# An SSM convolution with a gated MLP and LoRA: the work ahead of the main loop in another order

## The chip, the cores and the metric

The kernel runs on one core of one Trainium2 chip. The metric is the device time of one execution in microseconds (us). The kernel before has a median of 1063.24 us over three runs (1063.15 to 1065.22).

The core's engines run side by side and meet only at semaphores: PE (TensorE, matrix products and transposes), DVE (VectorE), ACT (ScalarE), POOL (GpSimd) and SP (SyncE, which issues the transfers). Each works through its own list in order, so an instruction that waits holds everything behind it on that engine.

## The reference

The input x is 128 x 32 x 512, batch by channel by position, in fp32. Two layers follow each other, each added to its input.

The first is a diagonal state-space layer, a long convolution by channel:

```python
dtA = (-exp(log_A_real) + 1j * A_imag) * exp(log_dt)[:, None]      # 32 channels x 64 states
Cs  = C * (exp(dtA) - 1) / A
K   = 2 * einsum('hn,hnl->hl', Cs, exp(dtA[:, :, None] * arange(512))).real
u_m = x * (arange(512) < length[:, None])
x   = x + (causal_convolution(u_m, K) + u_m * D[:, None]) * mask
```

The second is a gated MLP from 512 to 1376 features and back, with LoRA adapters of rank 16, one of 16 chosen by each batch row's index:

```python
gate = x @ W_gate.T + 0.5 * (x @ A_gate[i].T) @ B_gate[i].T        # up likewise
act  = silu(gate) * up
x    = x + act @ W_down.T + 0.5 * (act @ A_down[i].T) @ B_down[i].T
```

All products are in fp32. The kernel writes each as three products of halves (high by high, low by high, high by low, L1423 to L1425), so every operand is first split into a rounded high part (by ACT as a rule) and the rest (by DVE).

## The kernel before

**The main loop.** The batch of 128 rows stands on the partitions; eight tiles of four channels follow each other, 512 tokens each for the MLP. A tile runs over eleven chunks of the 1376 features. During a tile the next tile's convolutions are made, and all weights stay in SBUF. The diff doesn't touch this loop.

**The prelude** is all that must be there before the first tile can start, and it ends with `first_weights` (L1616), the first products of x with the gate weights. Behind it come the low-rank parts of the first chunk and then the loop.

At its start come the coefficients of the convolution kernel. ACT makes exponentials and sines, DVE reduces the angles of the sines, and POOL's function `coefficients` turns the parameters `prm` (32 channels on the partitions, 64 states a slot) into `pack`, by small dependent steps that each wait for the one before (`pool_step`). PE transposes `pack` (L1405), DVE puts it into `g_fac`, PE multiplies it with the waves in `trig` (L1415), the sums go through `k_sb` into DRAM as `kernel_rows`, and from there SP loads the Toeplitz tiles `toep` (L570), one for each channel.

All the rest stands in one list of steps, `self.plan`, which PE, ACT and DVE each walk, picking their share of every step:

- W n: one chunk of the MLP weights, PE's 13 transposes into the `down` banks (L1397) in four kinds (gate, up, down, LoRA A of down), then copies into `wg_all` and `wd_all`. The chunks are loaded by SP into `stage`, which holds two of them: the load of one waits until the chunk two before it is transposed. Chunks 0 and 1 stand ahead of the plan; `w[0]` to `w[8]` are chunks 2 to 10, called W2 to W10 below.
- O m: the LoRA B matrices of gate, up and down (m = 0, 1, 2) cast on ACT and split on DVE into `order`.
- B n: eighteen jobs of four transposes each (L1376), of `order` into one PSUM bank; one copy takes the bank to `b`, by DVE for even n and by ACT for odd n. B0 to B7 belong to gate, B8 to B15 to up, B16 and B17 (wider) to down. The bank of a job is `self.b_bank[n % 4]`.
- A m: the transposes of LoRA A (L1366). K: the kernel sums moved. F: PE waits until all copies of A and B are done.
- V j: DVE's masking of u, channel j. U j: PE's transposes of it (L1440) and its split, `uT_hi` by ACT and `uT_lo` by DVE (L1133). T j: the Toeplitz tile split, `th` by ACT and `tl` by DVE (L1138). C j: the convolution, twelve matmuls. D j: DVE's mask and residual. X j: the transposes and the split of the result, `xT`.
- R: each engine waits until everything is prepared.

Behind the plan PE makes `lora_in` (the product of `xT` with LoRA A, L1423 to L1425 in `ring<-xT,a`), while ACT and DVE split the first gate weights (`split_gate`, `wgs_hi` and `wgs_lo`). The banks named `ring` are taken in turn by U, C, X and what follows; `td` and `down` are others. Jobs of `order` stand on banks that the ring also uses.

The Toeplitz tiles of channels 0 and 1 are asked for as soon as the kernel rows are stored; those of channels 2 and 3 behind the loads of chunk 7 (`if fc == 7`, L603), each waiting for a free `toep` buffer.

Of the kernel before, what the change touches and what calls it, by code (L numbers as in the profile page):

```python
# [11 lines left out]
ALU = mybir.AluOpType  # L12
# [33 lines left out]
EARLY = 2  # L46
SLOTS = 2 * KINDS
# [27 lines left out]
class Shared:  # L75
# [78 lines left out]
    def gpsimd(self, pool):  # L154
# [27 lines left out]
        pool.iota(self.pos[:, :], [[1, L]], base=0, channel_multiplier=0,  # L182
                  allow_small_or_imprecise_dtypes=True).then_inc(sem("consts"), 1)
# [58 lines left out]
class Variant:  # L242
# [14 lines left out]
    def __init__(self, nc, ctx, sem, args, common, groups, ht, stacked):  # L257
# [123 lines left out]
        if stacked:  # L381
            def blocks(first, n):
# [30 lines left out]
        self.CONSTS = 11  # L413
        self.PADDED = 4
# [93 lines left out]
    def stacked_jobs(self):  # L508

        jobs = []  # L510
        for m in range(2):
            for o in range(2):
                order = self.order[m][o][:, :, :, :].bitcast(F32)
                for g in range(RANK // 4):

                    bank = self.b_bank[len(jobs) % 4]
# [4 lines left out]
        for o in range(2):  # L521
            bank = self.b_bank[len(jobs) % 4]
# [16 lines left out]
    def sync(self, sp):  # L539
# [47 lines left out]
        sp.wait_ge(sem("padded"), self.PADDED)  # L587
# [63 lines left out]
    def gpsimd(self, pool):  # L651
        sem = self.sem
        pool.memset(self.wg_all[:, 0, :], 0.0).then_inc(sem("padded"), 1)
        pool.memset(self.wd_all[:, 0, :], 0.0).then_inc(sem("padded"), 1)
        pool.memset(self.g_fac[:, :, :], 0.0).then_inc(sem("padded"), 1)
        pool.memset(self.zeros[:, :], 0.0).then_inc(sem("padded"), 1)
# [4 lines left out]
        self.coefficients(pool)  # L661
# [18 lines left out]
    def coefficients(self, pool):  # L680
# [16 lines left out]
        z, by_c, by_c_turned, n, by_a, by_a_turned, s_re, s_im = 11, 14, 16, 18, 20, 22, 24, 25  # L697
        ea, a_re, twice, mag1, squares, inv = 2, 3, 4, 8, 11, 13
# [1007 lines left out]
```

## Time and profile before

| what | value |
|---|---|
| median of the runs | 1063.24 us |
| the profiled execution, its own time | 1064.53 us |
| its span | 1062.7 us |
| PE busy | 1032.8 us (97%) |
| DVE, ACT, POOL busy | 49%, 39%, 7% of the span |
| the chain that ended last | PE 91%, DVE 1%, the rest unnamed or under 1% |

Here is the page's view of the span in 40 slices of 26.6 us (a digit is the busy share of a slice in tenths), the two rows of PE and of POOL:

```profile
PE   5779999999999999999999999999999999999997
...
POOL 7200000010000000010000100000000100000000
```

PE is short of work only in the first three slices, and those hold the prelude. All readings of the section after the next are from the first 100 us.

### The profile page before, as it was taken

The page shows a single profiled execution, that of the slowest core. Times are in us where ns is not written, and L with a number is a line of the kernel's source. Part 1 is how long each engine was busy: PE and PEld are TensorE (multiplying, and loading weights), DVE is VectorE, ACT ScalarE, POOL GpSimd, SP SyncE. Part 2 cuts the span into 40 slices and gives each one's busy share as a digit, 9 for nine tenths or more (in the row PEclk, how much of TensorE's full clock was granted, in tenths as well). Part 3 has the DMA queues.
Part 4 walks back from the last instruction along what each step waited for, and adds up shares of the span by engine and source line. Part 5 has one row for each costly group of instructions (what it writes and reads, how often), then busy time and mean ns, then how long its engine had stood idle before and what let it go on. Part 6 is the DMA issues. An engine that isn't in the chain of part 4 may idle for free.

```text
span 1062.7 us, 12977 instructions
## 1 busy us (share of the span) xinstructions
PE 1032.8 (97%) x4837; PEld 857.2 (81%) x4837; DVE 519.8 (49%) x711; ACT 411.6 (39%) x611; POOL 72.9 (7%) x89
## 2 busy tenths in 40 slices
PE   5779999999999999999999999999999999999997
PEld 4777888888888888888888888888888888888886
DVE  6675444544437344464445444373444644454333
ACT  4646332533335323353235333353233532344231
POOL 7200000010000000010000100000000100000000
PEclk9999999999999999999999999999999999999999
DMA  7540000020002010020000200020100200000001
GB/s 213 167 135 1 20 21 1 1 79 20 20 0 79 0 39 0 0 79 20 20 0 0 79 20 20 0 79 0 39 0 0 79 20 20 0 0 40 1 1 42
DMA packets 23360, 35.94 MB, mean 34 GB/s; under 512 B 4236, under 2 KB 11208, under 8 KB 22312
## 3 DMA queue, kind: packets, MB, share of 16 engines
q1 hardware_dynamic: 23336, 35.64, 10.8%
q8 instruction: 13, 0.21, 0.1%
q14 instruction: 11, 0.09, 0.0%
HBM read 27.16 MB, written 8.47 MB: 34 GB/s over the span
## 4 chain that ended last, share of the span: by engine, by line
PE 91%; DVE 1%; ACT 0%; issue 0%; ACTq 0%; DVEq 0%
PE ring L1425 17%; PE ring L1424 17%; PE ring L1423 17%; PE ring L1489 8%; PE down L1425 7%; PE down L1424 7%; PE down L1423 7%; PE td L1424 2%; PE td L1425 2%; PE td L1423 2%; PE down L1544 1%; PE ring L1440 1%; PE ring L1453 1%; DVE wgs_lo L1119 0%; DVE resid L1253 0%
## 5 line engine op out<-in xcount | busy, mean ns | idle before, releaser
L1423 PE MATMUL ring<-xT_hi,wgs_hi 128*128 128x512 f32 x704 | 277.6, 394 | 1.1 <-DVE silu L1247 0.6
L1425 PE MATMUL ring<-xT_hi,wgs_lo 128*128 128x512 f32 x704 | 275.8, 392 | 0.0
L1424 PE MATMUL ring<-xT_lo,wgs_hi 128*128 128x512 f32 x704 | 274.7, 390 | 0.0
L1247 DVE TENSOR_TENSOR silu<-silu,ring 128x512 f32<-128x512 f32 (+1 forms) x88 | 60.4, 687 | 264.0 <-PE ring L1489 258.8
L1423 PEld LDWEIGHTS ring<-xT_hi,wgs_hi 128*128 128x128 f32 x704 | 132.3, 188 | 29.6 <-DVE silu L1247 1.1
L1425 PEld LDWEIGHTS ring<-xT_hi,wgs_lo 128*128 128x128 f32 x704 | 132.2, 188 | 28.4
L1424 PEld LDWEIGHTS ring<-xT_lo,wgs_hi 128*128 128x128 f32 x704 | 132.3, 188 | 27.7
L893 ACT CAST act_hi<-silu 128x512 fp32r<-128x512 f32 (+1 forms) x88 | 54.7, 622 | 255.9 <-DVE silu L1247 255.9
L1423 PE MATMUL down<-wds_hi,act_hi 128*128 128x512 f32 (+1 forms) x352 | 137.6, 391 | 0.0
L1425 PE MATMUL down<-wds_hi,act_lo 128*128 128x512 f32 (+1 forms) x352 | 137.2, 390 | 0.0
L1424 PE MATMUL down<-wds_lo,act_hi 128*128 128x512 f32 (+1 forms) x352 | 137.1, 389 | 0.0
L1119 DVE TENSOR_TENSOR wgs_lo<-wg_all,wgs_hi 128x1024 fp32r<-128x1024 f32 x88 | 107.6, 1224 | 26.9 <-ACT wgs_hi L809 26.6
L887 ACT ACTIVATE silu<-ring 128x512 f32<-128x512 f32 (+1 forms) x88 | 52.7, 599 | 144.6 <-PE ring L1489 142.2
L677 POOL TENSOR_TENSOR u_mask<-x_in,len_mask 128x512 f32<-128x512 f32 x28 | 45.0, 1616 | 807.0 <-DMA x_in<-in_x 807.0
L809 ACT CAST wgs_hi<-wg_all 128x1024 fp32r<-128x1024 f32 x88 | 92.2, 1049 | 0.9 <-ACT wg_all L782 0.9
L1270 DVE TENSOR_TENSOR act_lo<-silu,act_hi 128x512 fp32r<-128x512 f32 (+1 forms) x88 | 60.9, 691 | 55.0 <-ACT act_hi L893 55.0
L1124 DVE TENSOR_TENSOR wds_lo<-wd_all,wds_hi 128x640 fp32r<-128x640 f32 x88 | 75.9, 863 | 16.1 <-ACT wds_hi L815 16.1
L815 ACT CAST wds_hi<-wd_all 128x640 fp32r<-128x640 f32 x88 | 64.0, 727 | 37.5 <-PE down L1425 37.3
L1424 PEld LDWEIGHTS down<-wds_lo,act_hi 128*128 128x128 f32 (+1 forms) x352 | 66.1, 188 | 14.1
L1423 PEld LDWEIGHTS down<-wds_hi,act_hi 128*128 128x128 f32 (+1 forms) x352 | 66.1, 188 | 14.1
L1425 PEld LDWEIGHTS down<-wds_hi,act_lo 128*128 128x128 f32 (+1 forms) x352 | 66.1, 188 | 13.8
L1489 PE MATMUL ring<-low_lo,b 128*128 128x512 f32 (+1 forms) x176 | 69.8, 397 | 0.0
(197 smaller groups left out, 1154.7 us busy)
## 6 DMA issues: line engine op xcount, KB each, us to landing
toep<-kernel_rows SPq DMA_DIRECT2D x32, 256.0 KB, 4.0
x_in<-in_x SPq DMA_DIRECT2D x28, 256.0 KB, 3.0
out_x<-resid SPq DMA_DIRECT2D x7, 1024.0 KB, 4.5
stage<-in_L_cond_W_gate SPq DMA_DIRECT2D x10, 256.0 KB, 4.5
stage<-in_L_cond_W_up SPq DMA_DIRECT2D x10, 256.0 KB, 4.8
stage<-in_L_cond_W_down SPq DMA_DIRECT2D x10, 256.0 KB, 5.1
resid<-in_x SPq DMA_DIRECT2D x1, 1024.0 KB, 7.8
out_x<-resid SPq DMA_DIRECT2D x4, 256.0 KB, 2.8
```

The source lines that it names most:

```text
L809: act.copy(self.wgs_hi[:, fc % 2, :], self.wg_all[:, fc, :]).then_inc(sem("wg_hi"), 1)
L815: act.copy(self.wds_hi[:, fc % 2, :], self.wd_all[:, fc, :]).then_inc(sem("wd_hi"), 1)
L887: act.activation(self.silu[0:rows, :], self.bank(t, ("g", fc))[0:rows, 0:self.tok], ACT.Silu)\
L893: act.copy(self.act_hi[0:rows, fc % 2, :], self.silu[0:rows, :]).then_inc(sem("act_hi"), 1)
L1119: dve.tensor_tensor(self.wgs_lo[:, fc % 2, :], self.wg_all[:, fc, :], self.wgs_hi[:, fc % 2, :].bitcast(F32), ALU.subtract).then_inc(sem(" ...
L1124: dve.tensor_tensor(self.wds_lo[:, fc % 2, :], self.wd_all[:, fc, :], self.wds_hi[:, fc % 2, :].bitcast(F32), ALU.subtract).then_inc(sem(" ...
L1247: dve.tensor_tensor(silu, silu, self.bank(t, ("u", fc))[0:features(fc)[1], 0:tok], ALU.mult)\
L1270: dve.tensor_tensor(self.act_lo[0:rows, fc % 2, :], self.silu[0:rows, :], self.act_hi[0:rows, fc % 2, :].bitcast(F32), ALU.subtract).then_ ...
L1423: pe.matmul(out, lh, rh, start=start, stop=False)
L1424: pe.matmul(out, lh, rl, start=False, stop=False)
L1425: return pe.matmul(out, ll, rh, start=False, stop=stop)
L1489: last = pe.matmul(bank[0:n, :], self.b[m][o][:, first:first + n], low[:, 0, :], start=False, stop=o == 1, skip_group_check=fc == 0)
```

## The change

It touches the prelude alone.

- **POOL.** Three coefficient steps move from `coefficients` into the part of the program ahead of the branch on `apart` (in `Shared.gpsimd`). Five steps that reduce an angle move from DVE to POOL. The memsets, of which `g_fac` is halved, stand behind these five; the iota `pos` and the placing of D (`d_at`) move behind the coefficients. The factor 2 and the reciprocal are multiplied in earlier (`scaled`); the count of steps behind the sine stays near what it was.
- **The plan.** The order step is split into O (ACT's cast) and P (DVE's split). V 0 and V 1 stand behind W2, U 0 and U 1 behind B 3. Only W3 is left between B 7 and the first convolution. B 0 to B 7 still use four banks in turn, starting with those of the kernel sums; B 8 to B 17 all use one bank (`td`) and stand one by one, each with a wait for the copy of the one before, among the convolutions and the chunks W4 to W10. F waits for the first eight jobs only.
- **Weights.** `split_gate` for the first product moves from behind the plan to a step S ahead of W10. PE's wait for everything (R) moves behind `first_weights`.
- **Loads.** The Toeplitz tiles of channels 2 and 3 are asked for behind the loads of chunk 5, and the zeros of `kernel_rows` wait for their own memset alone.
- **ACT** moves the gate and up part of chunk 0 ahead of the last sine.

```diff
--- before.py
+++ after.py
...
-            self.b_bank = [banks[0], banks[1], banks[RING], banks[RING - 1]]
+            self.b_bank = [banks[RING], banks[RING - 1], banks[0], banks[1]]
...
-            self.plan = [("O", 0), ("K",)] + blocks(0, 2) + [w[0]] + blocks(2, 2) + [("O", 1), w[1]] + blocks(4, 4) + \
...
+            self.plan = [("O", 0), ("P", 0), ("K",)] + blocks(0, 2) + [w[0], ("V", 0), ("V", 1)] + blocks(2, 2) + \
...
-                    bank = self.b_bank[len(jobs) % 4]
+                    bank = self.b_bank[len(jobs) % 4 if len(jobs) < SHARED_B else 0]
...
-            if fc == 7:
+            if fc == (EARLY + 3 if self.stacked else 7):
                 for j in range(nx, ht):
                     load_toep(0, j, j)
...
+        done[0] = SUMMED
+        pool.wait_ge(sem("rate_step"), 1)
+        angle = pack[:, 0, 0:N]
+        step(pool.tensor_scalar(prm[:, near, :], angle, ROUND, None, ALU.add))
+        step(pool.tensor_scalar(prm[:, near, :], prm[:, near, :], ROUND, None, ALU.subtract))
+        step(pool.tensor_tensor(prm[:, 6, :], prm[:, near, :], angle, ALU.subtract))
+        step(pool.tensor_scalar(prm[:, whole, :], prm[:, 6, :], 0.25, 0.25, ALU.is_gt, ALU.subtract))
+        step(pool.tensor_tensor(prm[:, 7, :], prm[:, 6, :], prm[:, whole, :], ALU.subtract))
+        assert done[0] == ANGLES_E
+        pool.memset(self.zeros[:, :], 0.0).then_inc(sem("zeroed"), 1)
+        pool.memset(self.g_fac[:, :, NA:], 0.0).then_inc(sem("padded"), 1)
...
-        angle_e = prm[:, 6, :]
-        reduced(angle_e, pack[:, 0, 0:N], prm[:, 5, :], None)
-        step(dve.tensor_scalar(prm[:, 4, :], angle_e, 0.25, 0.25, ALU.is_gt, ALU.subtract))
-        step(dve.tensor_tensor(prm[:, 7, :], angle_e, prm[:, 4, :], ALU.subtract))
...
+            if n in (2, 3):
+                pe.wait_ge(sem("dve_step"), ANGLES_B)
+            if n in (6, 7):
+                pe.wait_ge(sem("ring_free"), n - 5)
+            if n < SHARED_B:
+                wait(pe, sem(f"b_moved{n % 2}"), n // 2 - 1)
+            elif n == SHARED_B:
+                pe.wait_ge(sem("ab_lo"), 1)
+            else:
+                pe.wait_ge(sem(f"b_moved{(n - 1) % 2}"), (n + 1) // 2)
...
         lora_in(-1)
         first_weights(0)
+        if self.stacked:
+            self.prepared(pe)
```

The new plan from the last job ahead of the first convolution on reads so (`conv(j)` is C j, D j; `blocks(n, 1)` is B n; w[2] is W4):

```python
                [("O", 2), ("A", 0), ("A", 1), w[1], ("P", 2), ("V", 2), ("F",), ("T", 0), ("T", 1)] + \
                conv(0) + blocks(8, 1) + [("U", 2), w[2], ("V", 3)] + blocks(9, 1) + [("T", 2)] + \
                conv(1) + blocks(10, 1) + [("X", 0), ("U", 3), w[3]] + blocks(11, 1) + [("T", 3)] + \
                conv(2) + blocks(12, 1) + [("X", 1), w[4]] + blocks(13, 1) + \
                conv(3) + blocks(14, 1) + [("X", 2), w[5]] + blocks(15, 1) + [("X", 3), w[6]] + blocks(16, 1) + \
                [w[7], ("S", 1), ("S", 0)] + blocks(17, 1) + [w[8], ("R",)]
```

The order of three engines shows where the instructions stand. First POOL behind its branch, before: four memsets, the placing of D, then the coefficient steps in `prm`.

```order
L1655 COMPARE_AND_BRANCH
L653 MEMSET wg_all 128x1024
L654 MEMSET wd_all 128x640
L655 MEMSET g_fac_58 128x1024
L656 MEMSET zeros 32x128
L658 AFFINE_SELECT d_at<-d_all 128x32
L702 TENSOR_SCALAR prm<-prm 32x64
L703 TENSOR_TENSOR prm<-prm 32x128
L704 TENSOR_TENSOR prm<-prm 32x64
L708 TENSOR_TENSOR prm<-prm 32x128
```

And POOL at the same place now: L702 to L704 have become L186 to L190 ahead of the branch, L715 to L719 are the angle steps that DVE had.

```order
L190 TENSOR_TENSOR prm<-prm 32x64
L1691 TENSOR_LOAD apart
L1691 ISA x2
L1692 COMPARE_AND_BRANCH
L715 TENSOR_SCALAR prm<-pack 32x64
L716 TENSOR_SCALAR prm<-prm 32x64
L717 TENSOR_TENSOR prm<-prm,pack 32x64
L718 TENSOR_SCALAR prm<-prm 32x64
L719 TENSOR_TENSOR prm<-prm 32x64
L721 MEMSET zeros 32x128
L722 MEMSET g_fac_58 128x32x16
```

The placing of D has left this stretch. Next DVE in the middle of the prelude, before, up to the first convolution's result (L1148): the masks of u (L1304) follow the copies of fourteen jobs, and the splits of u and of the tile alternate.

```order
L1304 TENSOR_TENSOR x_mid<-resid,len_mask 128x512 x2
L1029 CAST bd_1<-ring 128x4x128
L1024 TENSOR_TENSOR a_lo<-td,a_hi 128x4x64
L1024 TENSOR_TENSOR a_lo<-ring,a_hi 128x4x64
L1105 COPY wd_all<-down 128x512
L1104 COPY wd_all<-down 128x32
L1105 COPY wd_all<-down 128x80
L1133 TENSOR_TENSOR uT_lo_63<-ring,uT_hi_62 128x512
L1138 TENSOR_TENSOR tl_65<-toep,th_64 128x512
L1133 TENSOR_TENSOR uT_lo_63<-ring,uT_hi_62 128x512
L1138 TENSOR_TENSOR tl_65<-toep,th_64 128x512
L1148 TENSOR_TENSOR x_mid<-ring,len_mask 128x512
```

DVE now, from the splits of u (now L1154) to those of the tiles (now L1159):

```order
L1154 TENSOR_TENSOR uT_lo_63<-ring,uT_hi_62 128x512 x2
L1053 CAST b_1<-td 128x4x86
L1058 TENSOR_TENSOR order_1<-stage_b_1,order_1 86x16x16
L1060 TENSOR_TENSOR order_1<-stage_b_1,order_1 86x16x64
L1053 CAST b_1<-ring 128x4x86
L1048 TENSOR_TENSOR a_lo<-td,a_hi 128x4x64
L1048 TENSOR_TENSOR a_lo<-ring,a_hi 128x4x64
L1126 COPY wd_all<-down 128x512
L1125 COPY wd_all<-down 128x32
L1126 COPY wd_all<-down 128x80
L1058 TENSOR_TENSOR order_1<-stage_bd,order_1 128x4x16
L1060 TENSOR_TENSOR order_1<-stage_bd,order_1 128x4x64
```

Behind these stand one mask of u and both splits of the tiles, then the first convolution's result. Last PE ahead of its first convolution, before: the last four jobs of up and the two wide ones of down (L1376), A (L1366), W6 and the transposes of u for two channels.

```order
L1376 MATMUL ring<-ident,order_1 128x86 x8
L1376 MATMUL td<-ident,order_1 128x86 x4
L1376 MATMUL ring<-ident,order_1 128x86 x4
L1376 MATMUL ring<-ident,order_1 128x128 x8
L1366 MATMUL td<-ident,stage_a 128x80 x4
L1366 MATMUL ring<-ident,stage_a 128x80 x4
L1397 MATMUL down<-ident,stage 128x128 x12
L1397 MATMUL down<-ident,stage 128x80
L1440 MATMUL ring<-ident,x_mid 128x128 x8
L1423 MATMUL ring<-th_64,uT_hi_62 128x512
```

And PE now, from the end of the first convolution (its last three matmuls, now L1458 to L1460) to the next: a job (now L1411), the transposes of u for channel 2 (now L1475), W4 (now L1432), a job.

```order
L1458 MATMUL ring<-th_64,uT_hi_62 128x128
L1459 MATMUL ring<-tl_65,uT_hi_62 128x128
L1460 MATMUL ring<-th_64,uT_lo_63 128x128
L1411 MATMUL td<-ident,order_1 128x86 x4
L1475 MATMUL ring<-ident,x_mid 128x128 x4
L1432 MATMUL down<-ident,stage 128x128 x12
L1432 MATMUL down<-ident,stage 128x80
L1411 MATMUL td<-ident,order_1 128x86 x4
L1458 MATMUL ring<-th_64,uT_hi_62 128x512
```

Ten jobs and three chunks (W4 to W6) have thus left the place ahead of the first convolution and stand behind it.

## Rows read from the trace of the kernel before

**Rows 1.** Stretches: us, busy us (instructions) by engine, PE's granted clock, DMA share, GB/s.
```profile
50.00:51.00 1.00, 1.00 (x3) 0.81 (x3) 0.75 (x2) 0.00 (x0) 0.00 (x0) 0.50 0.26 88
...
90.00:100.00 10.00, 10.00 (x45) 8.16 (x44) 5.29 (x6) 3.89 (x6) 0.00 (x0) 1.00 0.01 2
```
**Rows 2.** Timeline of PE, prelude: start us, us, instruction, [idle before it <-releaser].
```profile
21.37 0.42 PE L1405 MATMUL td<-ident,pack 32*128 32x32 f32 x2 [0.57 <-POOL pack L726]
...
27.81 1.35 PE L1376 MATMUL ring<-ident,order 86*128 86x86 f32 x8
...
28.96 1.64 PE L1397 MATMUL down<-ident,stage 128*128 128x128 f32 x13
...
30.43 0.46 PE L1376 MATMUL td<-ident,order 86*128 86x86 f32 x4
...
31.03 1.55 PE L1397 MATMUL down<-ident,stage 128*128 128x128 f32 x13
...
49.70 0.77 PE L1423 MATMUL ring<-th,uT_hi 128*128 128x512 f32 x1 [1.65 <-DVE tl L1138]
...
53.03 0.28 PE L1425 MATMUL ring<-th,uT_lo 128*128 128x128 f32 x1
...
67.25 0.48 PE L1423 MATMUL ring<-th,uT_hi 128*128 128x512 f32 x1
...
69.21 1.57 PE L1397 MATMUL down<-ident,stage 128*128 128x128 f32 x13
...
74.32 0.47 PE L1423 MATMUL ring<-xT_hi,a_hi 128*128 128x512 f32 x1 [1.29 <-issue]
...
77.84 0.50 PE L1423 MATMUL ring<-xT_hi,wgs_hi 128*128 128x512 f32 x1 [0.47 <-DVE wgs_lo L1119]
```
**Rows 3.** Timeline of POOL (GpSimd) behind the branch.
```profile
7.75 0.95 POOL L653 MEMSET wg_all<- 128x1024 f32 x1 [1.21 <-DVE apart L222]
...
9.26 0.99 POOL L655 MEMSET g_fac<- 128x1024 f32 x1
...
11.47 0.26 POOL L658 TENSOR_SCALAR_AFFINE_SELECT d_at<-d_all 128x32 f32<-128x32 f32 x1 [1.07 <-DMA d_all<-in_L_cond_D]
...
11.72 0.38 POOL L702 TENSOR_SCALAR prm<-prm 32x64 f32<-32x64 f32 x1
...
13.05 0.45 POOL L708 TENSOR_TENSOR prm<-prm 32x128 f32<-32x128 f32 x1
...
16.40 1.32 POOL L715 TENSOR_TENSOR prm<-prm 32x128 f32<-32x128 f32 x1
```
**Rows 4.** Timeline of DVE (VectorE), prelude.
```profile
16.12 1.28 DVE L1077 TENSOR_TENSOR trig<-trig,mags 128x1024 f32<-128x1024 f32 x1
...
28.06 0.69 DVE L1110 COPY k_sb<-td 128x512 f32<-128x512 f32 x1 [0.77 <-PE ring L1415]
...
33.31 0.42 DVE L1034 TENSOR_TENSOR order<-stage_b,order 86x256 fp32r<-86x256 f32 x1 [1.63 <-ACT order L926]
...
35.00 0.68 DVE L1105 COPY wd_all<-down 128x512 f32<-128x512 f32 x1
...
35.84 0.73 DVE L1029 CAST b<-ring 128x344 fp32r<-128x344 f32 x1
```
**Rows 5.** DMA: SP's issue of the first Toeplitz tiles, then transfers (count, KB, us to landing).
```profile
33.06 0.90 SPq L570 DMA_DIRECT2D toep<-kernel_rows  x2
...
toep<-kernel_rows SPq DMA_DIRECT2D x32, 256.0 KB, 4.0
...
x_in<-in_x SPq DMA_DIRECT2D x28, 256.0 KB, 3.0
...
stage<-in_L_cond_W_gate SPq DMA_DIRECT2D x10, 256.0 KB, 4.5
...
stage<-in_L_cond_W_down SPq DMA_DIRECT2D x10, 256.0 KB, 5.1
...
resid<-in_x SPq DMA_DIRECT2D x1, 1024.0 KB, 7.8
```

More of the change, by code:

```diff
@@ L46 @@
 EARLY = 2
+SHARED_B = 8
 SLOTS = 2 * KINDS
@@ L521, in stacked_jobs @@
         for o in range(2):
-            bank = self.b_bank[len(jobs) % 4]
+            bank = self.b_bank[0]
             order = self.order[2][o][:, :, :, :].bitcast(F32)
@@ L652, in gpsimd @@
         sem = self.sem
[L653 to L656, printed above, removed]
+        self.coefficients(pool)
+        pool.iota(self.shared.pos[:, :], [[1, L]], base=0, channel_multiplier=0,
+                  allow_small_or_imprecise_dtypes=True).then_inc(sem("pos_ready"), 1)
         pool.wait_ge(sem("d_in"), 16)
@@ L775, in scalar, with move @@
         prm = self.prm
-        def move(turn, n):
-            for kind in range(KINDS if turn < self.solo else 2):
+        def move(turn, n, kinds=None):
+            for kind in kinds or range(KINDS if turn < self.solo else 2):
                 act.wait_ge(sem("turned"), KINDS * turn + kind + 1)
@@ L800, in scalar @@
         act.wait_ge(sem("padded"), self.PADDED)
-        move(0, SHORT)
+        move(0, SHORT, (2, 3) if self.stacked else None)
         for fc in range(1, EARLY):
@@ L933, in scalar @@
                 self.scalar_stacked(act, *step)
+            elif step[0] == "S":
+                act.wait_ge(sem("b_turned"), 16)
+                split_gate(0, step[1])
             elif step[0] in "UTX":
                 ssm(0, -1, step)
-        split_gate(0, 1)
-        split_gate(0, 0)
+        if not self.stacked:
+            split_gate(0, 1)
+            split_gate(0, 0)
         low_high(-1)
@@ L1029, in vector_stacked @@
             dve.tensor_copy(target, bank).then_inc(sem("b_moved0"), 1)
-        elif step == "O":
+        elif step == "P":
             dve.wait_ge(sem(f"order_hi{n}"), 1)
@@ L1067, in vector @@
         assert done[0] == ANGLES_A
+        dve.wait_ge(sem("pool_step"), SUMMED)
+        step(dve.reciprocal(prm[:, 13, :], prm[:, 13, :]))
+        assert done[0] == INVERSE
         dve.wait_ge(sem("consts"), self.CONSTS)
@@ L1605, in tensor @@
                 for k in range(2):
-                    pe.wait_ge(sem(f"b_moved{k}"), self.B_JOBS // 2)
+                    pe.wait_ge(sem(f"b_moved{k}"), SHARED_B // 2)
             elif step[0] == "G":
                 self.tensor_groups(pe)
-            elif step[0] == "R":
+            elif step[0] == "R" and not self.stacked:
                 self.prepared(pe)
@@ L1613, in tensor @@
             elif step[0] in "UCX":
+                if self.stacked and step in (("U", 0), ("U", 1)):
+                    pe.wait_ge(sem(f"b_moved{step[1]}"), 2)
                 ssm(0, -1, step)
```

86 lines of the change are left out of this document (44 added, 42 removed).

## The prediction

> **What bounds the kernel now.** I read the stretches first. From 90 us on TensorE (PE) is busy without a gap, 10.00 of 10.00 us [rows 1], and so it stays to the end; nothing in that part is touched by the diff. What can move is the prelude ahead of it. There the row to look for is the first product of x with the gate weights, at 77.84 us [rows 2]: from it on PE follows a fixed list (that product, the low-rank parts, the first silu) until it is saturated. So the gain of the change is the number of us by which this product starts earlier, and no share of busy time tells it.
>
> Then I followed PE backwards through its timeline. Ahead of 77.84 stand a wait of 0.47 us for DVE's split of the weights and, at 74.32, one of 1.29 us behind all preparations [rows 2]. Ahead of these lie four convolutions, C0 at 49.70 to C3, with gaps between, and ahead of C0 all eighteen B jobs and five of the nine W blocks. C0 itself waited 1.65 us, for DVE's split of the Toeplitz tile [rows 2]. Its matmuls ran at the lower of PE's two clock levels: granted 0.50, which is 1.2 GHz [rows 1]. C0 took 3.6 us (49.70 to 53.03 + 0.28), C3 at 2.4 GHz 2.0 us (67.25 to 69.21) [rows 2]. The reader should see that before C0 PE is busy with jobs that the convolutions don't need, and after it PE waits for copies that jobs could have filled.
>
> **The change, term 1: the coefficients on Pool.** In before Pool's fourteen dependent steps begin at 13.05 and end at PE's transposes of pack at 21.37 [rows 2, 3], 8.3 us. Moved out of the time behind the branch (Pool's memset at 7.75 comes after it): three steps, 13.05 - 11.72 = 1.3 us, now run while Pool waits for the branch; the placing of D with its wait, 1.07 + 0.26 = 1.3 us; half of the memset of g_fac, 0.5 us [rows 3]. Added there: five angle steps in place of DVE's four, at the 0.44 us that one of the three costs, 2.2 us. The start of the fourteen becomes 13.05 - 1.3 - 1.3 - 0.5 + 2.2 = 12.2, and I add 0.3 because the branch's load can't begin before the third step is done: 12.5. The list is again fourteen steps (two doublings less, two scalings more). One of the fourteen took 1.32 us, where the row of the same shape at 13.05 took 0.45: it stood beside DVE's first product of sines and magnitudes, at 16.12, and the step beside the second was held likewise [rows 3, 4]. These products come earlier too, since DVE loses its angle steps, and still fall inside Pool's list, so I keep that stall. Pack is ready 0.5 us earlier. Bounds: 1.7 us more if both stalls go, and 4.4 us later if each of the five added steps stretches to 1.32.
>
> What would stretch them is DVE's reductions, which run at the same time but take one operand from PSUM. The Trainium skill (SBUF — State Buffer, section "Who interferes with whom") says that only the port pair that VectorE and GpSimd share causes contention and that it is an exclusive lock; section "SBUF: two separate sides" names as its holder on VectorE's side an operation in a two-port mode or with two SBUF inputs. By it the five steps aren't held and the sum stays as it is; the long row, beside a product of two SBUF operands, agrees. If any DVE operation held them, the 4.4 us above would be due, and the gain below would be zero.
>
> **Term 2: from the coefficients to C0.** The sums that end at 27.81 in before end at 27.3. B0 and B1 now use the two banks that hold those sums, so they wait for the copies out of them, which begin 0.25 us after PE has gone on and take 0.69 [rows 2, 4]: B0 at 28.4, 0.6 us later than before. A pair of B jobs takes 31.03 - 30.43 = 0.60 and a W block 30.43 - 28.96 = 1.47 us [rows 2]. W2 thus stands at 29.0, as it did. ACT's list up to the cast of the second order (copies of W2, B3) is unchanged, so this cast ends where DVE waited for it, at 33.3 [rows 4]. Now come the new rows: ACT's two casts of u (0.6 each), DVE's first split of u at 34.0, and from 34.6 on DVE has a queue of its own up to the split of the Toeplitz tile. It holds the second split of u 0.7, two casts of B 2 x 0.73, the order's two subtractions 1.7 (33.31 to 35.00), two splits of A 2 x 0.4 (half as wide as a copy of 0.69), W3's moves 0.84 (35.00 to 35.84), the third order (a third of the second's width) 0.5, the mask of u 0.7 and the split itself 0.7 [rows 4]. That is 7.4 us without overlap, and some 0.1 less for each of six instructions that don't depend on the one ahead: 6.8. C0 starts at 41.4, against 49.70: 8.3 us earlier. The tile has landed by then: in before it was asked for at 33.06, now no later, and such a load takes 4.0 us [rows 5]. PE has nothing to do in the last 3 us before C0.
>
> **Term 3: from C0 to the first product with weights.** In before 77.84 - 49.70 = 28.1 us. What PE has to do there now: C0 at the low clock 3.6 (a wait stands ahead of it as before), three convolutions at the high one 6.0, W4 to W10 at 1.47 each 10.3, eight B jobs 2.4, two of 512 columns 0.9 (by width, 0.30 x 128/86), two transposes of u and four of x at 0.45 (four of the thirteen pieces of a W block) 2.7, and the low-rank input product 3.0 (74.32 to 77.84, less the wait of 0.47) [rows 2]. Together 28.9. The two waits of 1.29 and 0.47 go, as the splits of the first weights now stand ahead of W10 on ACT and DVE.
>
> New waits: the ten late jobs share one bank. The next job needs the copy of the one before, behind the two DVE operations on the convolution's result: 0.3 + 2 x 0.69 + 0.73 = 2.4 us, and PE has W 1.47 + 0.45 + 0.30 = 2.2 to fill it. So 0.2 at four places, 0.8. And the loads at the end: those of W9 are issued as W7 leaves its buffers. Between the two lie 1.0 (rest of W7) + 0.3 + 0.45 + 1.47 + 0.45 = 3.7 us of PE's work, but a load lands 4.5 to 5.1 us after its issue [rows 5]. With 0.4 for the issue that is a wait of 1.2, and about 0.3 for each of the three pieces behind: 2.0; W10 the same with more cover, 0.5. Term 3 is 28.9 + 0.8 + 2.5 = 32.2, 4.1 us longer than before. Bounds: with loads as quick as x_in, 3.0, the 2.5 vanish; with 7.8 as the large one of x, three us more at W9 and as much at W10 [rows 5]. C0 at the high clock would take 1.6 off.
>
> **Sum.** 41.4 + 32.2 = 73.6 against 77.84: 4.2 us. The profiled execution took 1064.5 (a span of 1062.7 and 1.8 around it), so it would take 1060.3; the median of the runs is 1.3 lower, so I put the changed kernel's at 1063.24 - 4.2 = 1059.0.
>
> **Rivals.**
> R1, the clock stays low. If PE's new waits between jobs keep it at 1.2 GHz past C0, three convolutions cost 1.6 more each, 4.8, and the 0.8 of bank waits goes: 1063.0. For it: in before C0 was slow after a wait of only 1.65 us. Against it: no gap over 0.3 us follows C0 in the sum. The Trainium skill (TensorE: Matmul & The Clock Gate, "HAM oscillation — how this bites in real kernels") says that waits for data between bursts put PE back to its low clock, and each burst after starts cold. By it C0 is slow, as counted, and each wait at the tail's loads would be the next candidate. The row at 50 us agrees.
> R2, the loads at the tail. SP's queue now holds the two later Toeplitz tiles ahead of W6, no longer ahead of W8, and they wait for DVE's splits of the first two. If the loads of W9 and W10 land 1.5 us later each, 3 us go: 1062.0, no change. For it: 5.1 us of landing stand against 3.7 of cover, with nothing to spare. Against: both tiles are asked for 10 us before W8's loads.
> R3, slower: the one shared bank. If the W block isn't there to cover the copies (its load late, or ACT's odd jobs behind casts of x), each of the four convolutions pays the whole 2.4 - 0.3 and the two wide jobs as much: 6 x 2.1 = 12.6 more, 1071.6. From 0.7 us a job on (4.2 over six) the gain is gone. Against: the copies have an engine each, which the sum leaves mostly idle.
> R4, better: C0 at 2.4 GHz (1.6) and quick loads at the tail (2): 1055.4.
>
> **How the numbers follow.** The forecast, a gain of 3 to 6, gets 0.63; R4 0.13; R1 0.10; R2 0.08; R3 0.06. A measurement of this kernel tells about 0.2%, 2.1 us, from no change. Forecast, R4 and a little of R2 are faster: 0.77; R1 and most of R2 no change: 0.17; R3 slower: 0.06. Range: from R4's 1055.4 to 1062.3, between R2 and R1.
>
> **What would show it.** Pack's transposes at 20.9; C0 at 41.4 at clock 0.50, right behind DVE's split of the tile and with 3 us of idle PE ahead; later convolutions of 2.0 us; PE's waits for stage tiles only at W9 and W10; the first product with weights 4.2 us earlier with no wait of its own, and the distance from it to the saturated part unchanged. Wrong, if C0 starts after 44, if waits for the bank's copies sum to more than 2 us, or if the loads at W5 to W8 are waited for.

## The result

The changed kernel takes 1060.87 us, the median of ten runs (1058.16 to 1061.61), against 1063.66 for the kernel before in ten runs (1062.66 to 1065.22). By the ratio of the runs, 0.9967 with an interval of 0.9958 to 0.9976, it is 3.5 us faster (2.6 to 4.5); the two medians lie 2.8 apart.

| what | before | after |
|---|---|---|
| the profiled execution, its own time | 1064.53 us | 1060.67 us |
| its span | 1062.7 us | 1058.9 us |
| PE busy | 1032.8 us | 1032.4 us |
| DVE, ACT, POOL busy | 49%, 39%, 7% | 49%, 39%, 7% |
| first product with weights | 77.84 us | 72.70 us |
| PE behind the wait for the first silu | 88.32 us | 83.12 us |
| last work of DVE ends | 1058.70 us | 1053.75 us |

The timeline of PE in the changed kernel, the prelude (columns as in [rows 2], to which it answers): pack's transposes, W2, C0, a chunk and two jobs between convolutions, W9, W10, the first product with weights, and the product behind the silu.

```profile
20.49 0.42 PE L1440 MATMUL td<-ident,pack 32*128 32x32 f32 x2 [3.63 <-POOL pack L742]
...
29.12 2.90 PE L1432 MATMUL down<-ident,stage 128*128 128x128 f32 x13
...
42.31 0.74 PE L1458 MATMUL ring<-th,uT_hi 128*128 128x512 f32 x1 [3.03 <-DVE tl L1159]
...
46.56 1.54 PE L1432 MATMUL down<-ident,stage 128*128 128x128 f32 x13
48.23 0.49 PE L1411 MATMUL td<-ident,order 86*128 86x86 f32 x4
48.51 0.47 PE L1458 MATMUL ring<-th,uT_hi 128*128 128x512 f32 x1
...
50.46 0.48 PE L1411 MATMUL td<-ident,order 86*128 86x86 f32 x4
...
64.92 1.86 PE L1432 MATMUL down<-ident,stage 128*128 128x128 f32 x13
...
67.79 2.23 PE L1432 MATMUL down<-ident,stage 128*128 128x128 f32 x13 [0.35 <-DMA stage<-in_L_cond_W_gate]
...
72.70 0.39 PE L1458 MATMUL ring<-xT_hi,wgs_hi 128*128 128x512 f32 x1
...
83.12 0.51 PE L1458 MATMUL ring<-xT_hi,wgs_hi 128*128 128x512 f32 x1 [0.67 <-DVE silu L1268]
```

The reader should see three things. C0 starts 7.4 us earlier than in [rows 2], behind an idle of 3.03 us that DVE's split of the tile ends. From there to the first product pass 30.39 us with one small wait for a load. And W2 takes 2.90 us where it took 1.64 in [rows 2].

The last is a matter of the clock. Stretches of the changed kernel (columns as in [rows 1]):

```profile
20.00:25.00 5.00, 2.06 (x9) 1.93 (x10) 3.81 (x8) 0.00 (x0) 4.13 (x10) 0.50 1.05 337
25.00:30.00 5.00, 4.21 (x24) 3.92 (x23) 3.52 (x7) 1.22 (x2) 4.24 (x10) 0.50 0.09 17
30.00:35.00 5.00, 4.40 (x34) 4.06 (x32) 1.39 (x3) 4.35 (x10) 1.55 (x3) 0.79 0.69 178
```

PE idled 3.63 us ahead of pack. Within this idle its granted clock fell to 0.50, its lower level of 1.2 GHz, and stayed there until 32 us. In the kernel before this stretch ran at 1.00; there chunk 1 was transposed right ahead of pack, and PE idled 0.57 us. No step of the prediction had this.

POOL's list in the changed kernel, answering to [rows 3]: the first angle step, the first of the fourteen steps, and the two that were held.

```profile
7.86 0.37 POOL L715 TENSOR_SCALAR prm<-pack 32x64 f32<-32x64 f32 x1 [0.62 <-issue]
...
12.14 0.45 POOL L726 TENSOR_TENSOR prm<-prm 32x128 f32<-32x128 f32 x1
...
14.81 1.32 POOL L733 TENSOR_TENSOR prm<-c_raw,prm 32x128 f32<-32x128 f32 x1
16.21 1.18 POOL L734 TENSOR_TENSOR prm<-prm 32x64 f32<-32x64 f32 x1
```

The angle steps beside DVE's reductions take 0.31 to 0.43 each, so nothing holds them. The two long ones stand beside DVE's products of sines and magnitudes, as in the kernel before.

### The profile page after: what moved, and what is told of

It is laid out like the page before. It is cut to its first block, busy times and chain, and to the rows that moved or that the text cites. A ratio compares the mean times of both kernels' runs of the same rounds, so it can differ in the third digit from the quotient of the medians.

```text
span 1058.9 us, 12983 instructions
## 1 busy us (share of the span) xinstructions
PE 1032.4 (97%) x4837; PEld 857.1 (81%) x4837; DVE 517.4 (49%) x707; ACT 411.0 (39%) x611; POOL 71.8 (7%) x94
## 4 chain that ended last, share of the span: by engine, by line
PE 94%; DVE 2%; POOL 2%; ACT 1%; issue 1%; DMA 0%; POOLq 0%; DVEq 0%; ACTq 0%
PE ring L1460 18%; PE ring L1459 18%; PE ring L1458 18%; PE ring L1524 8%; PE down L1460 7%; PE down L1459 7%; PE down L1458 7%; PE td L1459 2%; PE td L1460 2%; PE td L1458 2%; PE ring L1488 1%; PE down L1579 1%; PE ring L1475 1%; PE down L1432 1%; DMA stage<-in_L_cond_W_down 0%
## 5 line engine op out<-in xcount | busy, mean ns | idle before, releaser
L1458 PE MATMUL ring<-xT_hi,wgs_hi 128*128 128x512 f32 x704 | 277.6, 394 | 0.7 <-DVE silu L1268 0.7
L1460 PE MATMUL ring<-xT_hi,wgs_lo 128*128 128x512 f32 x704 | 275.9, 392 | 0.0
L1458 PEld LDWEIGHTS ring<-xT_hi,wgs_hi 128*128 128x128 f32 x704 | 132.4, 188 | 28.7 <-DVE silu L1268 1.1
L1460 PEld LDWEIGHTS ring<-xT_hi,wgs_lo 128*128 128x128 f32 x704 | 132.2, 188 | 28.3
L1458 PE MATMUL down<-wds_hi,act_hi 128*128 128x512 f32 (+1 forms) x352 | 137.7, 391 | 0.0
L1460 PE MATMUL down<-wds_hi,act_lo 128*128 128x512 f32 (+1 forms) x352 | 137.2, 390 | 0.0
L1458 PEld LDWEIGHTS down<-wds_hi,act_hi 128*128 128x128 f32 (+1 forms) x352 | 66.2, 188 | 14.1
L1460 PEld LDWEIGHTS down<-wds_hi,act_lo 128*128 128x128 f32 (+1 forms) x352 | 66.1, 188 | 13.8
```

Of the source, the lines that this page charges most:

```text
L1458: pe.matmul(out, lh, rh, start=start, stop=False)
L1460: return pe.matmul(out, ll, rh, start=False, stop=stop)
```

## The experiments

Twelve runs follow; two of them repeat the two kernels without an edit. Ratios are to the kernel before, run on the same chip in the same rounds; at some 1064 us, 0.001 is 1.06 us.

**The coefficients alone.** The kernel before with everything new on POOL, ACT and DVE ahead of pack, and the old plan and loads.

```diff
-        self.CONSTS = 11
+        self.CONSTS = 10
...
-        pool.wait_ge(sem("dve_step"), ANGLES_B)
-        step(pool.tensor_scalar(prm[:, twice, :], prm[:, inv, :], 2.0, None, ALU.mult))
+        step(pool.tensor_scalar(pair(scaled), pair(scaled), 2.0, None, ALU.mult))
```

> Term 1 alone: the kernel before with the new order of coefficients (Pool's early steps, the angle steps on Pool, chunk 0 moved earlier on ACT), and the old plan. In the changed kernel pack is ready at 20.49 instead of 21.37, but PE's clock falls to 0.50 from 18.3 to 32 us, since PE idles 3.63 us ahead of pack. Theory A (the 0.9 us of pack are eaten by the low clock): PE's jobs B0 to B3 and W2 run at 0.50 here too, and the first product with weights comes at 77.8, within 0.7 of the kernel before; time ratio 0.999 to 1.001. Rival B (term 1 carries a good part of the gain): the first product at 76.9 or earlier, ratio 0.998 to 0.999. Rival C (the low clock costs more than pack gives): first product at 78.5 or later.

Measured: ratio 1.0004 (0.9994 to 1.0014). PE's timeline:

```profile
20.48 0.42 PE L1414 MATMUL td<-ident,pack 32*128 32x32 f32 x2 [3.62 <-POOL pack L735]
...
28.07 1.57 PE L1406 MATMUL down<-ident,stage 128*128 128x128 f32 x13
...
76.67 0.50 PE L1432 MATMUL ring<-xT_hi,wgs_hi 128*128 128x512 f32 x1 [0.46 <-DVE wgs_lo L1128]
```

Pack is 0.9 earlier and the clock falls behind the idle of 3.62 us, as theory A has it, but it is back by W2, which takes 1.57. The first product is 1.2 earlier than in [rows 2], more than A allows, while the time excludes what B asks for. The trace is of an execution 1.3 us under its own median (1064.21 against 1065.53), so one trace doesn't decide here; the twelve runs do: this part alone gains nothing that can be measured. What takes the gain isn't shown. In this trace PE also waits 1.74 us for the loads of W4 and is granted 0.50 from 35 to 41 us, so that C0 stands at 50.07, no earlier than in [rows 2].

**The plan alone.** The new plan, jobs, waits and loads on the old coefficients.

```diff
-            self.plan = [("O", 0), ("K",)] + blocks(0, 2) + [w[0]] + blocks(2, 2) + [("O", 1), w[1]] + blocks(4, 4) + \
+            self.plan = [("O", 0), ("P", 0), ("K",)] + blocks(0, 2) + [w[0], ("V", 0), ("V", 1)] + blocks(2, 2) + \
```

> The new plan alone, on the old coefficients: jobs one by one among the convolutions, splits ahead of the last chunk, loads of the later Toeplitz tiles earlier, but pack at 21.4 as before. Theory A: the whole gain is the plan's. Chunk 1 is transposed late enough that PE idles under 1 us ahead of pack, the clock stays at 1.00 up to 40 us, W2 takes 1.5 instead of 2.9, and C0 stands at 41.5 to 42.5 as in the changed kernel (42.31), the first product at 72 to 73 (72.70 there); ratio to the kernel before 0.995 to 0.997. Rival B: the plan needs the earlier pack; C0 comes 0.9 later than in the changed kernel, 43.2, the first product at 73.6; ratio 0.9975.

Measured: ratio 0.9963 (0.9950 to 0.9975), as large a gain as the changed kernel's. PE's timeline:

```profile
21.30 0.42 PE L1431 MATMUL td<-ident,pack 32*128 32x32 f32 x2 [0.50 <-POOL pack L733]
...
29.38 1.55 PE L1423 MATMUL down<-ident,stage 128*128 128x128 f32 x13
...
41.41 0.47 PE L1449 MATMUL ring<-th,uT_hi 128*128 128x512 f32 x1 [3.02 <-DVE tl L1150]
...
71.58 0.40 PE L1449 MATMUL ring<-xT_hi,wgs_hi 128*128 128x512 f32 x1
```

Pack comes 0.8 later than in the changed kernel but C0 0.9 and the first product 1.1 earlier, since W2 takes 1.55 at the higher clock. Theory A holds; C0 and the first product are even 0.1 and 0.4 ahead of its ranges.

**Extra transposes ahead of pack.** They write a bank that B2 overwrites later.

```diff
         turn(1, P)
+            pe.wait_ge(sem("dve_step"), ANGLES_B)
+            for k in range(30):
+                pe.transpose(self.b_bank[2][:, k % 4 * P:(k % 4 + 1) * P], ident[:, :], ident[:, :])
```

> The changed kernel with thirty extra transposes of the identity on PE, written to a bank that nobody reads before it is written again, between chunk 1 and pack. They fill the 3.63 us in which PE idled. Theory A (the idle lets the clock fall, and the low clock up to 32 us puts W2 and with it the casts on ACT and C0 back by 1.2): clock 1.00 throughout 15 to 40 us, W2 at 1.5 instead of 2.9 us, C0 at 41.1 to 41.5, first product at 71.5 to 71.9 instead of 72.70, time 1 us under the changed kernel's. Rival B (what ACT and DVE do sets C0, the clock of the jobs doesn't matter): the clock stays up but C0 stays at 42.3 and the first product at 72.7. Rival C: the transposes delay pack's own by more than 0.3.

Measured: ratio 0.9955 (0.9943 to 0.9967), C0 at 42.61, first product at 73.56. The clock held over the wait for pack and fell in the next one, for `g_fac`: 0.76 from 20 to 25 us, 0.50 from 25 to 30. So W2 took 2.90 again and the experiment left its question open. It showed something else: the load of W9's third piece was 1.88 us late.

```profile
67.84 0.73 PE L1432 MATMUL down<-ident,stage 128*128 128x128 f32 x5 [1.88 <-DMA stage<-in_L_cond_W_down]
```

**Extra transposes ahead of pack and behind it.** Twenty more fill the wait for `g_fac`.

```diff
         last.then_inc(sem("pack_turned"), 1)
+        spin(20)
```

> As the kernel with thirty extra transposes ahead of pack, with twenty more between pack's transposes and the kernel sums, where the clock fell there. Theory A (the low clock costs 1.2 us ahead of C0): clock 1.00 up to 40 us, W2 at 1.5 instead of 2.9, C0 at 41.0 to 41.5 instead of 42.3 to 42.6, first product at 71.5 to 72 unless the loads of the last chunks are late. Rival B (C0 is set by something else): C0 stays above 42.

Measured: ratio 0.9966 (0.9953 to 0.9978). PE's timeline:

```profile
27.63 1.55 PE L1432 MATMUL down<-ident,stage 128*128 128x128 f32 x13
...
35.38 2.90 PE L1432 MATMUL down<-ident,stage 128*128 128x128 f32 x13
40.94 0.47 PE L1467 MATMUL ring<-th,uT_hi 128*128 128x512 f32 x1 [2.66 <-DVE tl L1159]
...
70.39 0.39 PE L1467 MATMUL ring<-xT_hi,wgs_hi 128*128 128x512 f32 x1
```

W2 is back to 1.55 and C0 comes 1.4 earlier than in the changed kernel, as theory A says. But the clock doesn't stay up to 40 us as A has it: PE idles 1.05 us ahead of B6, is granted 0.50 from 35 to 38 us, and W3 takes 2.90. The second trace of the changed kernel, further down, has the same idle there and the clock at 1.00. DVE waits 1.18 us for its copies, so without that C0 would be earlier still. The first product is 2.3 earlier, 1.1 ahead of A's range. The time doesn't show it: the runs go from 1057.57 to 1062.72.

**The splits of the first weights late.** S and PE's wait for everything back to their old places.

```diff
-                [w[7], ("S", 1), ("S", 0)] + blocks(17, 1) + [w[8], ("R",)]
+                [w[7]] + blocks(17, 1) + [w[8], ("R",)]
...
-        if self.stacked:
-            self.prepared(pe)
```

> The changed kernel with the splits of the first gate weights back behind the whole plan, and PE's wait for all preparations back ahead of the low-rank input product. Theory A: this part of the change was worth what the two waits of before cost, 1.29 and 0.47, and up to 1 us more, as ACT and DVE reach the splits only after chunk 10's copies: the first product comes 1.8 to 2.8 later than in the changed kernel, at 74.5 to 75.5. Rival B: the splits fit beside the low-rank input product (3 us), first product at most 0.8 later, at 73.5 or earlier.

Measured: ratio 0.9966 (0.9955 to 0.9977), which can't be told from the changed kernel. In the trace the two waits are back:

```profile
70.73 0.47 PE L1456 MATMUL ring<-xT_hi,a_hi 128*128 128x512 f32 x1 [1.03 <-DVE wd_all L1125]
...
74.16 0.51 PE L1456 MATMUL ring<-xT_hi,wgs_hi 128*128 128x512 f32 x1 [0.39 <-DVE wgs_lo L1139]
```

From C0 (41.97) to the first product pass 32.19 us, 1.8 more than the 30.39 of the changed kernel. That is theory A's lower end; the first product itself is 0.3 ahead of A's range, because C0 was 0.3 earlier in this execution. Why the 1.8 us don't show in the time stays open.

**A dose on C0.** Three extra masks on DVE ahead of the tile's split.

```diff
+                if self.stacked and step == ("T", 0):
+                    for n in range(3):
+                        dve.tensor_tensor(self.x_mid[:, 3, :], self.resid[:, 3, ::-1], self.len_mask[:, ::-1], ALU.mult)\
+                            .then_inc(sem("spun"), 1)
+                        dve.wait_ge(sem("spun"), n + 1)
```

> The changed kernel with three extra masks on DVE (0.69 us each and a wait on the one before, 2.1 to 2.2 us in all) ahead of the first Toeplitz tile's split, into a row of x_mid that is written again later. A dose on the start of C0 alone. Theory A (C0 is on the path, and from it on PE has hardly any slack): C0 at 44.4, the first product 1.5 to 2.2 later than in the changed kernel (72.70), at 74.2 to 74.9. Rival B (the loads of the last chunks set the first product, C0 has slack): the first product at 73.5 or earlier, as the waits for stage at W9 and W10 shrink.

Measured: ratio 0.9987 (0.9976 to 0.9998), beside 0.9956 for the changed kernel on the same chip, so 3.3 us slower.

```profile
44.87 0.77 PE L1463 MATMUL ring<-th,uT_hi 128*128 128x512 f32 x1 [5.21 <-DVE tl L1159]
...
75.76 0.40 PE L1463 MATMUL ring<-xT_hi,wgs_hi 128*128 128x512 f32 x1
```

The idle ahead of C0 grew by 2.18, the dose; C0 itself came 2.56 later, the rest from ahead of it. The first product is 3.06 later: all of C0's delay and 0.5 more, beyond theory A's range, and far from B. From C0 on nothing gave time back.

**The late Toeplitz tiles late again.**

```diff
-            if fc == (EARLY + 3 if self.stacked else 7):
+            if fc == 7:
```

> The changed kernel with the loads of the Toeplitz tiles of channels 2 and 3 back behind those of chunk 7. Theory A (the new plan needs them early): chunk 7's load waits until chunk 5 is transposed at 53.0, so the tiles are asked for at 54.2 and land 4.0 later, C2 starts at 60 instead of 53.29, and the first product 5 to 7 us later, at 78 to 80; the kernel is slower than the kernel before or equal, ratio 0.999 to 1.003. Rival B: PE does other work meanwhile, first product at 75 or earlier.

Measured: ratio 1.0052 (1.0038 to 1.0067), slower than the kernel before and 10.2 us slower than the changed one on the same chip. SP's queue and PE's timeline:

```profile
52.16 0.90 SPq L583 DMA_DIRECT2D toep<-kernel_rows  x2
```

```profile
60.44 0.78 PE L1458 MATMUL ring<-th,uT_hi 128*128 128x512 f32 x1
...
79.12 0.73 PE L1432 MATMUL down<-ident,stage 128*128 128x128 f32 x5 [1.73 <-DMA stage<-in_L_cond_W_down]
...
82.53 0.39 PE L1458 MATMUL ring<-xT_hi,wgs_hi 128*128 128x512 f32 x1
```

C2 starts at 60.44, where theory A put it, though the tiles were asked for 2 us earlier than A has it. The first product is 2.5 later than A's range, and the ratio too lies above it (at most 1.003): C2 ran at the lower clock behind its wait, and a load was 1.73 late at W10. Without this line of the diff the plan costs more than it gains.

**The kernel before and the changed kernel once more.** No edit, for second traces.

> The kernel before once more, for a second trace of it. In its first trace the last work of DVE ends 3.99 us ahead of the span's end, in the changed kernel's 5.15, in four variants of it 4.7 to 4.95; so 1.2 of the 5.1 us gained ahead of the loop seem lost behind it. Theory A: the end differs from one execution to the next, and this trace has 4.5 to 5.0. Rival B: the kernel before ends in 4.0 each time, and the changed kernels lose about 1 us there. The start should repeat: first product at 77.5 to 78.2.

> The changed kernel once more, for a second trace and for times on this chip beside the two others. If the traces repeat: C0 at 42.0 to 42.6, first product at 72.2 to 73.2, clock 0.50 between 19 and 31 us, end 4.5 to 5.2 behind DVE's last work; ratio to the kernel before 0.9955 to 0.9975.

Measured: for the kernel before 1065.92 us in its one run; for the changed kernel 0.9956 (0.9940 to 0.9972). The last work of DVE in the kernel before, second trace (span 1064.2 us):

```profile
1056.83 2.49 DVE L1253 TENSOR_TENSOR resid<-down,resid 128x512 f32<-128x512 f32 x4 [0.90 <-PE down L1544]
```

It ends at 1059.32, 4.88 us ahead of the span's end, where the first trace had 4.00. So the end differs between executions, theory A. In every other trace here it is 4.74 to 5.15, so the 1.2 us that the changed kernel's first trace seemed to lose there come from the short end in the first trace of the kernel before. The start of the kernel before nearly repeats (first product at 78.34, 0.1 outside the range), though its C0 stood at 53.33 there instead of 49.70. C0, the chunk and C1 behind it ran at 1.00 in this trace and took 3.1 us less; ahead of C0 stands the same wait of 1.65 us.

The changed kernel does not repeat so well. PE's timeline of its second trace, and the stretch that was at 0.50 in the first:

```profile
20.50 0.42 PE L1440 MATMUL td<-ident,pack 32*128 32x32 f32 x2 [3.12 <-POOL pack L742]
...
28.58 1.55 PE L1432 MATMUL down<-ident,stage 128*128 128x128 f32 x13
...
40.62 0.73 PE L1458 MATMUL ring<-th,uT_hi 128*128 128x512 f32 x1 [3.02 <-DVE tl L1159]
...
70.82 0.40 PE L1458 MATMUL ring<-xT_hi,wgs_hi 128*128 128x512 f32 x1
...
82.77 0.50 PE L1458 MATMUL ring<-xT_hi,wgs_hi 128*128 128x512 f32 x1 [0.65 <-DVE silu L1268]
```

```profile
20.00:25.00 5.00, 2.06 (x9) 1.92 (x10) 3.80 (x8) 0.00 (x0) 4.12 (x10) 1.00 1.00 313
```

The same program, and the clock stays up: the idle ahead of pack is 3.12 instead of 3.63, as chunk 1's last transposes ended 0.5 later. W2 takes 1.55, C0 comes 1.7 earlier, the first product 1.9 earlier. But the product behind the silu is only 0.35 earlier. In between stands DVE's `low_lo`, and beside it POOL's masks of u for the second tile:

```profile
73.27 1.82 DVE L1217 TENSOR_TENSOR low_lo<-low_f,low_hi 64x512 fp32r<-64x512 f32 x1 [0.76 <-ACT low_hi L872]
```

```profile
73.26 1.28 POOL L688 TENSOR_TENSOR u_mask<-x_in,len_mask 128x512 f32<-128x512 f32 x1 [36.11 <-DMA x_in<-in_x]
...
74.86 1.38 POOL L688 TENSOR_TENSOR u_mask<-x_in,len_mask 128x512 f32<-128x512 f32 x1 [0.32 <-DMA x_in<-in_x]
```

The two `low_lo` together took 3.52 us, where one takes 0.68 alone.

**The masks held.** POOL waits for the first silu before its first mask of the second tile.

```diff
                 self.put_in_order(pool, m)
+            pool.wait_ge(sem("silu_ready"), 1)
```

> The changed kernel with Pool's first masks of u for the second tile (u_mask) held until the first silu is done. In the second trace of the changed kernel the first product came at 70.82, 1.9 earlier than in the first (72.70), but the end of the wait for the first silu only 0.35 earlier (82.77 against 83.12): DVE's two low_lo took 1.82 and 1.70 there instead of 0.68, beside Pool's two masks. Theory A (a mask on Pool and an operation of two SBUF operands on DVE hold each other up): both low_lo at 0.68 to 0.70, and 10.3 to 10.6 us from the first product to the product behind the silu wait, whatever the first product's time. Rival B (something else stretches low_lo, as the transfers that land then): a low_lo over 1.0 here too. In the median time at most 1 us, within its interval.

Measured: ratio 0.9952 (0.9933 to 0.9970). DVE's timeline, and behind it PE's:

```profile
75.25 0.68 DVE L1218 TENSOR_TENSOR low_lo<-low_f,low_hi 64x512 fp32r<-64x512 f32 x1 [0.77 <-ACT low_hi L873]
76.54 0.68 DVE L1218 TENSOR_TENSOR low_lo<-low_f,low_hi 64x512 fp32r<-64x512 f32 x1 [0.60 <-ACT low_hi L873]
...
83.17 1.53 DVE L1146 TENSOR_TENSOR wds_lo<-wd_all,wds_hi 128x640 fp32r<-128x640 f32 x1
84.62 1.78 DVE L1292 TENSOR_TENSOR act_lo<-silu,act_hi 96x512 fp32r<-96x512 f32 x1
```

```profile
72.80 0.39 PE L1459 MATMUL ring<-xT_hi,wgs_hi 128*128 128x512 f32 x1
...
83.21 0.51 PE L1459 MATMUL ring<-xT_hi,wgs_hi 128*128 128x512 f32 x1 [0.67 <-DVE silu L1269]
```

Theory A holds twice over: both `low_lo` are at 0.68 and the distance is 10.41, and the masks, now at 82.74, hold DVE's next pair instead (1.53 and 1.78, against 0.83 and 0.68 in the changed kernel), where PE has work in store.

**A plan that follows from this.** All order casts first on ACT, DVE's later splits into its waits, the first tile's split right behind W3's copies, B8 and W4 ahead of C0, W10 behind the low-rank input product.

```diff
+            self.plan = [("O", 0), ("O", 1), ("O", 2), ("P", 0), ("K",)] + blocks(0, 2) + [w[0], ("V", 0), ("V", 1), ("P", 1)] + \
+                blocks(2, 2) + [("P", 2), ("U", 0), ("U", 1)] + blocks(4, 4) + [("A", 0), ("A", 1), w[1], ("F",), ("T", 0)] + \
+                blocks(8, 1) + [w[2], ("V", 2), ("T", 1)] + \
+                conv(0) + blocks(9, 1) + [("U", 2), w[3], ("V", 3)] + blocks(10, 1) + [("T", 2)] + \
...
         lora_in(-1)
+        if self.stacked:
+            turn(FC - 1, P)
```

> A plan of my own on the changed kernel, to test whether DVE's list ahead of the first tile's split and PE's idle behind W3 are what set C0: all three order casts stand first on ACT, DVE's splits of the second and third order fill its waits behind B0 and B2, the first tile is split right behind W3's copies, B8 and W4 stand ahead of C0 on PE, everything behind moves up one place, and W10 is transposed behind the low-rank input product. Theory A: C0 at 40 to 41.5, with PE idle under 1 us ahead of it and at the high clock (2.0 instead of 3.5 us), first product 4 to 6 us earlier than in the changed kernel, at 66.5 to 68.5; time 1055 to 1057, ratio to the kernel before 0.992. Rival B: C0 is bound by the tile's landing, stays at 42 or later; first product at 69 or later. Rival C: the loads of the last chunks take back the gain: waits for stage of over 2 us at W8 to W10, first product at 70 or later.

> The plan of my own with the fifty extra transposes that hold the clock up around pack. Theory A: W2 at 1.5 us, C0 0.5 to 1.2 earlier than without them, the first product likewise. Rival B: C0 is bound by the tile's landing, no gain from the clock; first product within 0.3.

Measured: 1055.99 us against 1064.14, ratio 0.9924 (0.9911 to 0.9938), faster than both kernels; with the extra transposes 0.9936 (0.9922 to 0.9951), no better. PE's timeline without them:

```profile
37.14 2.90 PE L1432 MATMUL down<-ident,stage 128*128 128x128 f32 x13
...
40.41 1.73 PE L1432 MATMUL down<-ident,stage 128*128 128x128 f32 x13
41.92 0.47 PE L1458 MATMUL ring<-th,uT_hi 128*128 128x512 f32 x1
...
67.10 0.48 PE L1458 MATMUL ring<-xT_hi,wgs_hi 128*128 128x512 f32 x1
```

C0 stands right behind W4 with no wait and takes 2.0 us. It is hardly earlier than in the changed kernel (42.31), 0.4 outside theory A's range, since W3 fell into a stretch at 0.50. But W4 and B8 (1.7 us) now stand where PE idled, C0 is 1.5 shorter, and of the waits for the bank and the last loads (2.3 in the changed kernel) some 0.5 are left, so the first product is 5.6 earlier. Behind the first silu 4.5 us of this are left (78.61 against 83.12). With the extra transposes C0 came 0.9 earlier, but the first product only 0.4, between that run's two theories; W2 took 1.55 without them too.

## Why the prediction held, and which steps missed

| step | forecast | first trace | second trace |
|---|---|---|---|
| pack's transposes | 20.9 | 20.49 | 20.50 |
| W2: start, duration | 29.0, 1.47 | 29.12, 2.90 | 28.58, 1.55 |
| C0 | 41.4 | 42.31 | 40.62 |
| from C0 to the first product | 32.2 | 30.39 | 30.20 |
| first product | 73.6 | 72.70 | 70.82 |
| from it to behind the silu | 10.48 | 10.42 | 11.95 |

The time came out 1.9 above the forecast of 1059.0 and inside the range. The gain is 3.5 by the ratio and 2.8 by the medians where 4.2 were forecast; in the repeat on another chip it is 4.7 (0.9956). The mechanism held: C0 moves ahead, bound by DVE's list up to the tile's split, and from C0 on PE's own work fills the time. In the trace C0 came 0.9 later than forecast and the rest took 1.8 less, so the sum was right in part by luck.

**Term 1** was sized at 0.5 us for pack and came to 0.88; the list of fourteen starts at 12.14, not 12.5. The step that failed is the one that let this go through to C0. It took PE's idle ahead of pack to cost nothing. In the first trace the clock fell behind that idle, W2 took twice its time, ACT's copies of it and the cast behind them ended at 34.6 instead of 33.3, and C0 was 0.9 late. In the second trace, with the clock up, this cast ended at 32.9 and C0 came at 40.62, so the low clock cost 1.7 us there. Measured at one clock, the plan alone (C0 at 41.41) against the second trace (40.62), the earlier pack is worth 0.8; where the clock falls, the changed kernel is 0.9 behind the plan alone at C0. Over many runs nothing of it shows: the plan alone has 0.9963, both together 0.9967 and 0.9956, the coefficients alone 1.0004.

**Term 2** had the path right: C0 at 0.50 right behind DVE's split, with 3.03 us of idle PE ahead. Its list was a little long: from the end of ACT's cast to C0 pass 7.75 us in both traces, where the sum has 8.1 (33.3 to 41.4). This and the earlier pack are why C0 is 0.8 ahead of the forecast where the clock stays up. The run with three masks more shows that DVE's list is what it waits for.

**Term 3** was 1.8 too long. The bank's waits are the 0.8 of the sum: from the start of the chunk to B9, B13 and B15 pass 1.67 us instead of 1.39, as each waits for the copy of the job before. The chunks take 1.39 each at the high clock, not 1.47, the later convolutions 1.95 and C0 3.49, the low-rank input product 2.89, which makes 0.9. The loads at the tail cost 1.5 instead of 2.5 in this trace, 0.35 of it a whole idle and the rest inside W9 and W10; in another they cost 1.88 at one piece. These two terms were sized too large.

**From the trace to the time.** 5.14 us gained at the first product are 4.95 at DVE's last work, and 3.8 in the span. The missing 1.15 is the end of the kernel, which the second trace of the kernel before shows to differ by 0.9 between executions. The first trace of before also lay 0.9 above the median of its later runs.

**The rivals.** R1 named the right thing at the wrong place: the clock fell ahead of C0, not past it; C1 to C3 took 1.95 each in both traces of the changed kernel. By the rule on waits between bursts in the Trainium skill (TensorE: Matmul & The Clock Gate, section "HAM oscillation — how this bites in real kernels"), the loads at the tail were the next candidates; there the clock stayed at 1.00 in both traces, with no idle over 0.35 us. R2's collision of the loads came in neither trace of the changed kernel (a piece of W9 was 1.88 late in the run with transposes ahead of pack), and the run with late tiles shows why the change had to move them: 10.2 us. R3's whole price would have needed a late chunk; none came late between the convolutions. R4's quick first convolution came in no trace of this plan, only in the plan that follows from it.

## What to carry to other kernels

Follow the engine that will be saturated back to its first step that can't wait, and ask which other engine's list that step waits for; here it was DVE's. Making one chain earlier can be worth nothing measurable: here the engine that waits for it idled longer and paid in clock in four of eight traces. Where it must idle, look for work that is due anyway: W4 put into the idle ahead of C0 left C0 at the higher clock. When one stage moves, look at what its loads now trigger: here POOL's masks of the next tile, which land on DVE's split.

## What the runs showed of the hardware

The same program had PE at 0.50 from 18 to 32 us in one execution and at 1.00 in another, and the first product moved by 1.9 us with it. In eight traces with the new coefficients and without extra transposes, the clock fell at the wait for pack in four and held in four. PE's idle there was 3.61 to 3.63 us in the four where it fell and 3.10 to 3.12 where it held. But the length of an idle doesn't decide alone: with the old coefficients PE idled 4.12 us ahead of chunk 1 and stayed at 1.00 in all three traces, and behind the same 1.65 us C0 took 3.6 us in one trace of the kernel before and 2.1 in the other. What decides it isn't shown. The Trainium skill (TensorE: Matmul & The Clock Gate, section "What's actually happening") says that one kernel shows different numbers of slow matmuls in different runs; these traces agree.

A mask on POOL (1.28 us) that starts 0.01 us ahead of DVE's `low_lo` holds it for 1.82 instead of 0.68, and POOL isn't held. In the first trace of the kernel before the order is the other way: a `low_lo` that starts 0.05 us ahead of the mask (79.77 against 79.82) takes 0.69, and the mask 1.79. The Trainium skill (SBUF — State Buffer, section "Who interferes with whom") says that a VectorE instruction with two SBUF inputs contends with a GpSimd instruction that reads SBUF, and that whoever issues first keeps the shared ports for its whole instruction. Both cases agree, and so does the run with the masks held, at the freed place and at the new one.

Executions of one kernel scatter more than its change is worth: the kernel before ran from 1061.5 to 1067.5 over all chips here. Only the ratios over many runs on one chip resolve the 0.3% here.
